# A decoder layer on one core: unit 0's dependent state operations, done between VectorE's group operations or by GpSimd

## The chip, the cores and the metric

The kernel runs on one core of one Trainium2 chip. The time is device microseconds of one execution of the whole program. Inputs and outputs lie in the chip's memory, all arithmetic is float32.

## The reference, cut

A decoder layer over x of shape (4, 512, 128), with layer norms after each of three parts: a state-space mixer, a cross attention to a context of 154 tokens, and a mixture of 15 experts with a shared one. Only the mixer matters here. Its core is a recurrence over 512 steps for each of 32 heads, with 32 states of 8 channels each and two state tensors z and s:

```python
def step(carry, inp):
    z, s = carry
    u_t, dt_t, k_t, Bz_t, Bx_t, Cz_t, Cx_t = inp
    dtE = dt_t[:, :, None, None]
    S = 1.0 / (1.0 + dt_t[..., None] * k_t[..., None] + (dt_t * dt_t)[..., None] * A)
    z = S[..., None] * (z - dtE * A[None, :, :, None] * s + dtE * (Bz_t[..., None] * u_t[:, :, None, :]))
    s = s + dtE * z + dtE * (Bx_t[..., None] * u_t[:, :, None, :])
    y = jnp.einsum('bhn,bhnd->bhd', Cz_t, z) + jnp.einsum('bhn,bhnd->bhd', Cx_t, s)
    return ((z, s), y)
...
y = (y + skip * value) * jax.nn.silu(gate)
return jnp.einsum('bti,oi->bto', y, W_out)
```

## The kernel before

A loop runs over the four sequences. One iteration has two blocks: the mixer, and then cross attention with the experts. Each engine has its own program in each block, written out by hand, and the engines meet through counting semaphores: `then_inc` counts an operation when it is done, `wait_ge` holds the engine's queue until a count is reached. Nothing is reordered: an engine does its operations in the order of its code.

In the mixer the 512 steps are cut into 16 chunks (`NC`) of 32 steps. The 32 heads are eight groups of four heads (`g` = 0 to 7), with 4 x 32 states on the 128 partitions and the groups are two units (`u` = 0, 1) of four groups. For every group VectorE does this, in this order (the line numbers are those of the profile):

- `normalise(g, BZ)`, L1364: a 128x512 product with one input in PSUM;
- `keys(g)`: L1388 and L1389 (16 elements), L1390 and L1394 (about 1024 elements), L1401 and L1403 (512 elements with strides), all from SBUF;
- `normalise(g, CX)`, L1364 again;
- `queries(g)`: L1413, L1416, L1420, L1425, each 1024 elements from SBUF;
- `mask(g - 1)`, L1434: 128x512 with one input in PSUM.

TensorE transposes the keys (`kt`), multiplies keys and queries within each chunk (`attend`, L895, which starts when the queries are done) and sums each chunk's input to the states (`chunk_inputs`, L911). ScalarE copies this to `dX` (`drain_dx`, L1126).

The states at the chunks' borders come from `chain(u, k)`, a strictly dependent row of 44 small operations (`CHAIN_STEPS`) for each unit: `moved` = state + dX (L1345, 64 elements a partition), `turned` = transition matrix `phi` times `moved` (L1347, 128 elements), new state `Xh` = the sum of its halves (L1352, 64 elements). Each waits for the one before it through the semaphore `state_steps`. Unit 0's chain needs the dX of groups 0 to 3. The helper `beside(g)` puts up to two of its operations behind most of VectorE's operations of groups 4 to 6 (and of group 4's queries), so that the waits of one row fall into the work of the other. Unit 1's chain runs on VectorE without company, after group 7, the head convolution and the last mask; it needs the last dX and ScalarE's last spread of unit 0.

ScalarE spreads the finished states into blocks for TensorE (`spread(u, b)`, L1138): `spread(0, 0)` and `spread(0, 1)` behind its work for group 6, `spread(0, 2)` and `spread(0, 3)` behind that for group 7. They wait for 8, 20, 32 and 44 steps of unit 0's chain, and `drain_dx(7)` stands behind the last.

GpSimd has little to do in this block: two operations for each unit that make `phi` (L1261, L1268, 256 elements), and then, once group 6's queries are done, a memset of the borders of `v_pad` (L1280). VectorE's head convolution for the next sequence (`head_conv`, L459 and L462, eight operations, between group 7 and the last mask) waits for this memset. In the other block GpSimd scales the experts' second weights (L1530, 17 operations).

Of the kernel before, what the change touches and what calls it, by code (L numbers as in the profile page):

```python
# [22 lines left out]
NC = T // L  # L23
HG = 4
G = H // HG
UG = 4
# [84 lines left out]
def build(nc, xT, x, ctxT, WinT, Wbc, WoutT, skip, A_log, dtb, cw, cb, Wq, bq, Wk, bk, Wv, bv,  # L111
# [8 lines left out]
    with ctx:  # L120
# [620 lines left out]
        with nc.Fori(0, B, hint_back_edge=True) as b:  # L741

            with nc.Block() as block:  # L743
# [510 lines left out]

                @block.gpsimd
                def _(pool):
# [20 lines left out]
                    for u in range(U):  # L1277
                        transitions(u)
                    pool.wait_ge(main_steps, MAIN_STEPS * (UG + 3))
# [3 lines left out]
                def _(dve):  # L1283
# [49 lines left out]
                    def chain(u, k):  # L1333

                        ch, part = divmod(k, 3)
                        last = slice(u * M, (u + 1) * M)
                        if k == 1:
                            dve.wait_ge(dx_done, UG * (u + 1))
                            dve.wait_ge(phi_done, 2 * (u + 1))
                            if u:  # L1340
                                dve.wait_ge(xbd_done, HG * (NC // SPREAD))
                        else:
                            dve.wait_ge(state_steps, made(state_steps))
                        if part == 0:
                            ins = dve.tensor_tensor(moved, Xh[:, ch], dX(u)[:, ch], ALU.add)  # L1345
                        elif part == 1:
                            ins = dve.tensor_tensor(  # L1347
                                turned, phi[:, :, last].rearrange("p (a j) (g c) -> p a j g c", a=2, g=UG)[:, :, :, :, ch]
                                .unsqueeze(4).to_broadcast([128, 2, 2, UG, DH]),
                                (moved if ch else dX(u)[:, 0]).unsqueeze(1).to_broadcast([128, 2, 2, UG, DH]), ALU.mult)  # L1350
                        else:
                            ins = dve.tensor_tensor(Xh[:, ch + 1], turned[:, :, 0], turned[:, :, 1], ALU.add)  # L1352
                        ins.then_inc(state_steps, one(state_steps))

                    def beside(g, count=2):

                        while g >= UG and count and made(state_steps) < CHAIN_STEPS:
                            count -= 1
                            chain(0, made(state_steps) + 1)

# [19 lines left out]
                    def keys(g):  # L1380
# [11 lines left out]
                        if g > UG:  # L1392
# [3 lines left out]
                        if g > UG:  # L1396
                            beside(g)
# [9 lines left out]
                    def queries(g):  # L1407
# [7 lines left out]
                        beside(g)  # L1415
                        dve.tensor_tensor(lanes2(2, g), lanes2(2, g), both(r[:, CX, :]),  # L1416
                                          ALU.mult).then_inc(main_steps, one(main_steps))
                        beside(g)
# [3 lines left out]
                        beside(g)  # L1422
# [5 lines left out]
                        beside(g)  # L1428
# [12 lines left out]
                    for u in range(U):  # L1441
                        if u == 0:
                            inverse_norms(0)
                        for g in range(u * UG, (u + 1) * UG):
                            if g == UG:
                                own_inputs(1)
                            normalise(g, BZ)
                            if g > UG:
                                beside(g)
# [4 lines left out]
                            if g > UG:  # L1454
                                beside(g)
                            if g == 0:
                                own_inputs(0)
                            queries(g)
                            if g:
                                mask(g - 1)  # L1460
                                beside(g)
# [26 lines left out]
                    for k in range(1, CHAIN_STEPS + 1):  # L1488
                        chain(1, k)
# [328 lines left out]
```

## Time and profile before

| | us |
|---|---|
| median of three runs | 1226.8 |
| the three runs | 1223.46, 2666.44, 1226.8 |
| profiled execution, its own time | 1234.29 |
| its span, first to last instruction | 1230.1 |
| mean granted TensorE clock | 0.781 of full speed |

| engine | busy us | share of the span | instructions |
|---|---|---|---|
| TensorE, matmuls | 952.5 | 77% | 16076 |
| TensorE, weight loads | 579.3 | 47% | 16076 |
| VectorE | 980.3 | 80% | 2159 |
| ScalarE | 545.8 | 44% | 1109 |
| GpSimd | 49.8 | 4% | 93 |

The profile names the engines PE (matmuls), PEld (weight loads), DVE (VectorE), ACT (ScalarE), POOL (GpSimd) and SP (SyncE, which only issues transfers). A row of a timeline gives the start and the duration in us, the engine, the line of the kernel, the operation, what it writes and reads with partitions x elements, and in brackets the idle time of the engine before it and who ended that. The span holds a preparation of 75 us and four iterations of about 290 us. The mixer of the first iteration runs from 75 to 290.

### The profile page before, as it was taken

The page shows a single profiled execution, that of the slowest core. Times are in us where ns is not written, and L with a number is a line of the kernel's source. Part 1 is how long each engine was busy: PE and PEld are TensorE (multiplying, and loading weights), DVE is VectorE, ACT ScalarE, POOL GpSimd, SP SyncE. Part 2 cuts the span into 40 slices and gives each one's busy share as a digit, 9 for nine tenths or more (in the row PEclk, how much of TensorE's full clock was granted, in tenths as well). Part 3 has the DMA queues.
Part 4 walks back from the last instruction along what each step waited for, and adds up shares of the span by engine and source line. Part 5 has one row for each costly group of instructions (what it writes and reads, how often), then busy time and mean ns, then how long its engine had stood idle before and what let it go on. Part 6 is the DMA issues. An engine that isn't in the chain of part 4 may idle for free. (4 is left out here: it accounts for less than half of the span.)

```text
span 1230.1 us, 37705 instructions
## 1 busy us (share of the span) xinstructions
PE 952.5 (77%) x16076; PEld 579.3 (47%) x16076; DVE 980.3 (80%) x2159; ACT 545.8 (44%) x1109; POOL 49.8 (4%) x93
## 2 busy tenths in 40 slices
PE   2049997767969997867896998776797989776797
PEld 0013455455643355545562355545564345555654
DVE  6977867997789666898698786798788886799778
ACT  2335543544436542464435544354434554254533
POOL 0000100000100100000200010000100010000020
PEclk7559995666989897576698988665698999566789
DMA  5642114105503105100902212310641210510360
GB/s 149 150 103 75 36 36 91 35 4 156 127 22 68 35 20 118 42 3 22 262 1 50 58 35 51 87 24 4 181 101 30 61 35 20 122 37 5 131 152 9
DMA packets 54896, 84.51 MB, mean 69 GB/s; under 512 B 27249, under 2 KB 34866, under 8 KB 51026
## 3 DMA queue, kind: packets, MB, share of 16 engines
q1 hardware_dynamic: 53154, 79.71, 25.5%
q10 hardware_dynamic: 1584, 2.43, 0.9%
q8 instruction: 131, 2.15, 0.8%
q14 instruction: 27, 0.22, 0.1%
HBM read 71.34 MB, written 3.37 MB: 61 GB/s over the span
## 5 line engine op out<-in xcount | busy, mean ns | idle before, releaser
L804 PE MATMUL bank<-vP,wbc_sb 128*128 128x512 f32 x256 | 150.8, 673 | 99.1 <-PEq L738 61.1
L895 PE MATMUL bank<-NT,kappa_sb 32*32 32x32 f32 x8192 | 130.4, 229 | 80.4 <-issue 61.3
L895 PEld LDWEIGHTS bank<-NT,kappa_sb 32*32 32x32 f32 x8192 | 120.5, 133 | 117.7 <-issue 90.2
L805 PE MATMUL bank<-vP,wbc_sb 128*128 128x512 f32 x256 | 140.8, 633 | 0.0
L536 DVE TENSOR_TENSOR prod<-NT,coef 128x256 f32<-128x256 f32 x279 | 118.6, 425 | 8.5 <-PEq L743 1.3
L544 DVE TENSOR_TENSOR NT<-NT,prod 128x256 f32<-128x256 f32 x279 | 118.8, 426 | 8.2
L804 PEld LDWEIGHTS bank<-vP,wbc_sb 128*128 128x128 f32 x256 | 45.9, 203 | 154.3 <-issue 132.2
L1645 ACT ACTIVATE room<-bank,um_sb 128x512 f32<-128x512 f32 x68 | 46.6, 686 | 112.3 <-PE bank L1575 112.3
L830 PE MATMUL bank<-rn,rn_pick_sb 32*128 32x256 f32 x256 | 79.4, 521 | 9.6 <-DVE rn L1326 8.4
L805 PEld LDWEIGHTS bank<-vP,wbc_sb 128*128 128x128 f32 x256 | 52.7, 206 | 69.0 <-issue 69.0
L1603 PEld LDWEIGHTS bank<-NT,room 128*128 128x128 f32 x480 | 62.7, 191 | 27.6 <-issue 26.8
L1575 PE MATMUL bank<-prod,NT 128*128 128x512 f32 x136 | 74.1, 628 | 0.0
L1579 PE MATMUL bank<-prod,NT 128*128 128x512 f32 x136 | 72.5, 616 | 0.0
L1721 DVE SCALAR_TENSOR_TENSOR room<-bank,room 128x128 f32<-128x128 f32 x240 | 67.5, 344 | 2.5
L1712 DVE SCALAR_TENSOR_TENSOR room<-bank,um_sb,room 128x512 f32<-128x512 f32 x68 | 50.8, 747 | 22.1 <-PE bank L1579 21.3
L1603 PE MATMUL bank<-NT,room 128*128 128x128 f32 x480 | 63.7, 276 | 0.0
L1138 ACT ACTIVATE NT<-Xh,own_sb 128x256 f32<-128x256 f32 (+1 forms) x128 | 51.1, 485 | 9.2 <-DVE Xh L1352 9.2
L870 PE MATMUL bank<-eye_sb,kappa_sb 128*128 128x128 f32 x256 | 49.8, 342 | 5.8 <-DVE kappa_sb L1403 5.7
L830 PEld LDWEIGHTS bank<-rn,rn_pick_sb 32*128 32x128 f32 x256 | 33.2, 225 | 42.4 <-issue 17.4
L1094 ACT ACTIVATE room<-bank 128x512 f32<-128x512 f32 x40 | 23.8, 595 | 62.9 <-PE bank L805 62.9
L934 PE MATMUL bank<-NT 128*32 128x32 f32 x1920 | 33.3, 237 | 19.5 <-issue 19.5
L1126 ACT ACTIVATE dX_sb<-bank 128x256 f32<-128x256 f32 x16 | 6.2, 388 | 92.8 <-PE bank L911 92.8
(217 smaller groups left out, 1712.4 us busy)
## 6 DMA issues: line engine op xcount, KB each, us to landing
coef<-scr_coef SPq DMA_DIRECT2D x72, 256.0 KB, 8.4
wbc_sb<-in_Wbc SPq DMA_DIRECT2D x34, 512.0 KB, 3.7
winv<-scr_rate SPq DMA_DIRECT2D x20, 512.0 KB, 18.2
room<-u_tok SPq DMA_DIRECT2D x128, 64.0 KB, 2.4
NT<-in_fc1T SPq DMA_DIRECT2D x8, 1024.0 KB, 6.7
NT<-in_fc2T SPq DMA_DIRECT2D x4, 896.0 KB, 8.0
coef<-scr_coef ACTq DMA_DIRECT2D x8, 256.0 KB, 5.5
vP<-in_xT SPq DMA_DIRECT2D x8, 256.0 KB, 4.0
```

The costliest lines, as they stand in the source:

```text
L536: dve.tensor_tensor(step_a, NT[:, 2:4, past].unsqueeze(1).to_broadcast([128, 2, 2, M]), coef[:, :, now].unsqueeze(2).to_broadcast([128, 2, ...
L544: dve.tensor_tensor(NT[:, :, now].rearrange("p (r j) m -> p r j m", r=2), NT[:, 0:2, past].unsqueeze(1).to_broadcast([128, 2, 2, M]), step ...
L804: pe.matmul(o[:, :], wbc_sb[:, slot, c, 0, :], vP[:, 0, :], start=True, stop=False)
L805: pe.matmul(o[:, :], wbc_sb[:, slot, c, 1, :], vP[:, 1, :], start=False, stop=True).then_inc(a_full, 1)
L830: ins = pe.matmul(bank[:, half * TH:half * TH + TH], weights, moving, start=True, stop=True)
L895: last = pe.matmul(o[r, ch * L:ch * L + L], kappa[r, :], q[r, :], start=(j == 0), stop=(j == 1))
L1138: act.activation(x_blocks(u, b)[:, (first - SPREAD * b) * 2 * UG:, h, :], Xh[:, first:SPREAD * b + SPREAD].rearrange("p n j g d -> p (n j ...
L1575: pe.matmul(P[4 + i % 2][:, :], fc1_sb(e)[:, 128:256], x2T, start=True, stop=True).then_inc(hg_full, 1)
L1579: pe.matmul(P[6 + i % 2][:, :], fc1_sb(e)[:, 0:128], x2T, start=True, stop=True).then_inc(hx_full, 1)
L1603: last = pe.matmul(P[e % 2][:, t * 128:t * 128 + 128], act_a[:, i % 2, t * 128:t * 128 + 128], fc2_sb(e), start=True, stop=True)
L1712: dve.scalar_tensor_tensor(out=act_a[:, i % 2, :], in0=P[6 + i % 2][:, :], scalar=fb_sb[:, e, 1:2], in1=ga[:, i % 2, :], op0=ALU.add, op1= ...
L1721: dve.scalar_tensor_tensor(out=acc[:, t, :], in0=P[e % 2][:, t * 128:t * 128 + 128], scalar=comb[:, t, e:e + 1], in1=acc[:, t, :], op0=ALU ...
```

## The change

`chain` takes the engine as its first argument and moves ahead of the programs of GpSimd and VectorE. All 44 operations of unit 0's chain are now in GpSimd's program, one behind the other, between the making of `phi` and the memset of `v_pad`. `beside` and its calls between VectorE's operations are gone. Unit 1's chain is as before, on VectorE. The operations themselves, their tiles and their waits are the same.

```diff
+                def chain(engine, u, k):
+
+                    ch, part = divmod(k, 3)
+                    last = slice(u * M, (u + 1) * M)
+                    if k == 1:
+                        engine.wait_ge(dx_done, UG * (u + 1))
+                        engine.wait_ge(phi_done, 2 * (u + 1))
+                        if u:
+                            engine.wait_ge(xbd_done, HG * (NC // SPREAD))
+                    else:
+                        engine.wait_ge(state_steps, made(state_steps))
+                    if part == 0:
+                        ins = engine.tensor_tensor(moved, Xh[:, ch], dX(u)[:, ch], ALU.add)
...
                     for u in range(U):
                         transitions(u)
+                    for k in range(1, CHAIN_STEPS + 1):
+                        chain(pool, 0, k)
+                    assert made(state_steps) == CHAIN_STEPS
                     pool.wait_ge(main_steps, MAIN_STEPS * (UG + 3))
                     pool.memset(v_pad[:, :, 0:3], 0.0).then_inc(pad_zeros, 1)
...
-                    def beside(g, count=2):
-
-                        while g >= UG and count and made(state_steps) < CHAIN_STEPS:
-                            count -= 1
-                            chain(0, made(state_steps) + 1)
...
                         dve.tensor_tensor(lanes2(0, g), lanes2(0, g), both(r[:, CZ, :]),
                                           ALU.mult).then_inc(main_steps, one(main_steps))
-                        beside(g)
                         dve.tensor_tensor(lanes2(2, g), lanes2(2, g), both(r[:, CX, :]),
                                           ALU.mult).then_inc(main_steps, one(main_steps))
-                        beside(g)
...
                     for k in range(1, CHAIN_STEPS + 1):
-                        chain(1, k)
+                        chain(dve, 1, k)
```

VectorE's program at group 4's queries and the start of group 5, before (`coef` and `room` hold the raw projections, `NT` the queries):

```order
L1413 TENSOR_TENSOR NT<-NT,room 128x2x32x16
L1347 TENSOR_TENSOR moved_sb<-phi,dX_sb 128x128
L1352 TENSOR_TENSOR Xh<-moved_sb 128x64
L1416 TENSOR_TENSOR NT<-NT,room 128x2x32x16
L1345 TENSOR_TENSOR moved_sb<-Xh,dX_sb 128x64
L1347 TENSOR_TENSOR moved_sb<-phi,moved_sb 128x128
L1420 TENSOR_TENSOR NT<-NT 128x2x32x16
L1352 TENSOR_TENSOR Xh<-moved_sb 128x64
L1345 TENSOR_TENSOR moved_sb<-Xh,dX_sb 128x64
L1425 TENSOR_TENSOR NT<-NT,winv 128x2x32x16
```

The same place of VectorE's program in the changed kernel, on to group 5's first product:

```order
L1406 TENSOR_TENSOR NT<-NT,room 128x2x32x16
L1408 TENSOR_TENSOR NT<-NT,room 128x2x32x16
L1411 TENSOR_TENSOR NT<-NT 128x2x32x16
L1415 TENSOR_TENSOR NT<-NT,winv 128x2x32x16
L1423 TENSOR_TENSOR winv<-bank,causal_sb 128x512
L1361 TENSOR_TENSOR coef<-coef,bank 128x512
```

The four operations of the queries now follow one another directly; the small ones are gone from between them. GpSimd's program for this block, before, with the pair that makes `phi` for each unit and the memset:

```order
L1261 TENSOR_TENSOR phi<-NT,winv 128x4x64
L1268 TENSOR_TENSOR phi<-phi,dt_last 128x4x64
L1261 TENSOR_TENSOR phi<-NT,winv 128x4x64
L1268 TENSOR_TENSOR phi<-phi,dt_last 128x4x64
L1280 MEMSET raw_sb 128x2x3
```

GpSimd's program in the changed kernel, from the second pair to the end of the chain's second round:

```order
L1283 TENSOR_TENSOR phi<-NT,winv 128x4x64
L1290 TENSOR_TENSOR phi<-phi,dt_last 128x4x64
L1269 TENSOR_TENSOR moved_sb<-phi,dX_sb 128x128
L1274 TENSOR_TENSOR Xh<-moved_sb 128x64
L1267 TENSOR_TENSOR moved_sb<-Xh,dX_sb 128x64
L1269 TENSOR_TENSOR moved_sb<-phi,moved_sb 128x128
L1274 TENSOR_TENSOR Xh<-moved_sb 128x64
```

The round of three lines goes on until 44 operations are made, and the memset (now L1305) comes behind the last of them.

## Rows read from the trace of the kernel before

**Rows 1.** Windows view: us, busy of PE, PEld, DVE, ACT, POOL; clock, DMA, GB/s

```profile
204.70:258.60 53.90, 39.70 (x1435) 28.60 (x1436) 52.41 (x99) 30.66 (x83) 0.10 (x1) 0.69 0.10 23
```

**Rows 2.** Waits of VectorE in the same stretch: total us, times, longest

```profile
DVE moved_sb L1347 <- ACT wbc_sb L1126: 0.2, 1, 0.2
```

**Rows 3.** Timeline of VectorE, first iteration: start us, us, engine, line

```profile
205.54 1.23 DVE L1413 TENSOR_TENSOR NT<-NT,room 128x1024 f32<-128x1024 f32 x1
...
212.93 0.68 DVE L1364 TENSOR_TENSOR coef<-coef,bank 128x512 f32<-128x512 f32 x1
...
227.37 0.68 DVE L1364 TENSOR_TENSOR raw_sb<-raw_sb,bank 128x512 f32<-128x512 f32 x1
...
241.40 0.68 DVE L1364 TENSOR_TENSOR raw_sb<-raw_sb,bank 128x512 f32<-128x512 f32 x1
...
242.28 1.22 DVE L1390 TENSOR_TENSOR prod<-NT,raw_sb 128x1024 f32<-128x1024 f32 x1
...
245.61 1.12 DVE L1403 TENSOR_TENSOR kappa_sb<-prod 128x512 f32<-128x512 f32 x1
...
247.34 1.22 DVE L1413 TENSOR_TENSOR NT<-NT,raw_sb 128x1024 f32<-128x1024 f32 x1
...
251.07 1.22 DVE L1425 TENSOR_TENSOR NT<-NT,winv 128x1024 f32<-128x1024 f32 x1
252.21 0.68 DVE L1434 TENSOR_TENSOR winv<-bank,causal_sb 128x512 f32<-128x512 f32 x1
252.81 1.00 DVE L459 TENSOR_SCALAR raw_sb<-raw_sb,cw_sb,cb_sb 128x512 f32<-128x512 f32 x2
...
258.58 0.29 DVE L1347 TENSOR_TENSOR moved_sb<-phi,wbc_sb 128x128 f32<-128x128 f32 x1 [0.20 <-ACT wbc_sb L1126]
```

**Rows 4.** Timeline of GpSimd, first iteration

```profile
130.46 0.99 POOL L1261 TENSOR_TENSOR phi<-NT,winv 128x256 f32<-128x256 f32 x1 [129.62 <-ACT winv L1145]
131.53 1.31 POOL L1268 TENSOR_TENSOR phi<-phi,dt_last 128x256 f32<-128x256 f32 x1
134.11 1.27 POOL L1261 TENSOR_TENSOR phi<-NT,winv 128x256 f32<-128x256 f32 x1 [1.26 <-ACT winv L1145]
135.45 1.60 POOL L1268 TENSOR_TENSOR phi<-phi,dt_last 128x256 f32<-128x256 f32 x1
240.48 0.10 POOL L1280 MEMSET raw_sb<- 128x6 f32 x1 [103.43 <-DVE NT L1425]
```

**Rows 5.** Timeline of VectorE while those four ran

```profile
129.94 1.05 DVE L1401 TENSOR_TENSOR kappa_sb<-prod 128x512 f32<-128x512 f32 x1
130.83 1.53 DVE L1403 TENSOR_TENSOR kappa_sb<-prod 128x512 f32<-128x512 f32 x1
132.22 0.67 DVE L1364 TENSOR_TENSOR raw_sb<-raw_sb,bank 128x512 f32<-128x512 f32 x1
...
133.56 1.22 DVE L1413 TENSOR_TENSOR NT<-NT,raw_sb 128x1024 f32<-128x1024 f32 x1
134.71 1.75 DVE L1416 TENSOR_TENSOR NT<-NT,raw_sb 128x1024 f32<-128x1024 f32 x1
136.49 1.64 DVE L1420 TENSOR_TENSOR NT<-NT 128x1024 f32<-128x1024 f32 x1
```

**Rows 6.** GpSimd's short operations, duration ns min/median/max

```profile
L1530 POOL TENSOR_SCALAR NT<-NT,um_sb x68: 364/372/610, 305.9 to 1175.2; 128x128 f32<-128x128 f32 x68
```

**Rows 7.** Timeline of TensorE, starts of two attend steps

```profile
225.98 2.02 PE L895 MATMUL bank<-NT,kappa_sb 32*32 32x32 f32 x128 [2.33 <-DVE NT L1425]
...
252.35 3.27 PE L895 MATMUL bank<-NT,kappa_sb 32*32 32x32 f32 x216 [2.74 <-DVE NT L1425]
```

**Rows 8.** Timeline of ScalarE

```profile
205.73 0.38 ACT L1126 ACTIVATE dX_sb<-bank 128x256 f32<-128x256 f32 x1 [15.71 <-PE bank L911]
...
251.05 3.31 ACT L1138 ACTIVATE NT<-Xh,own_sb 128x256 f32<-128x256 f32 x8
258.16 0.38 ACT L1126 ACTIVATE wbc_sb<-bank 128x256 f32<-128x256 f32 x1 [3.81 <-PE bank L911]
```

More of the change, by code:

```diff
@@ L1253, in _ @@
                                    ACT.Copy).then_inc(qkv_done, 1)
+                def chain(engine, u, k):
[10 more added lines that the diff above has]
+                        ins = engine.tensor_tensor(moved, Xh[:, ch], dX(u)[:, ch], ALU.add)
+                    elif part == 1:
+                        ins = engine.tensor_tensor(
+                            turned, phi[:, :, last].rearrange("p (a j) (g c) -> p a j g c", a=2, g=UG)[:, :, :, :, ch]
+                            .unsqueeze(4).to_broadcast([128, 2, 2, UG, DH]),
+                            (moved if ch else dX(u)[:, 0]).unsqueeze(1).to_broadcast([128, 2, 2, UG, DH]), ALU.mult)
+                    else:
+                        ins = engine.tensor_tensor(Xh[:, ch + 1], turned[:, :, 0], turned[:, :, 1], ALU.add)
+                    ins.then_inc(state_steps, one(state_steps))
                 @block.gpsimd
@@ L1331, in inverse_norms @@
                         assert made(rn_steps) == RN_STEPS * (u + 1)
[L1333 to L1353, printed above, removed]
-                    def beside(g, count=2):
-                        while g >= UG and count and made(state_steps) < CHAIN_STEPS:
-                            count -= 1
-                            chain(0, made(state_steps) + 1)
                     def normalise(g, c):
@@ L1414, in queries @@
                                           ALU.mult).then_inc(main_steps, one(main_steps))
-                        beside(g)
                         dve.tensor_tensor(lanes2(2, g), lanes2(2, g), both(r[:, CX, :]),
                                           ALU.mult).then_inc(main_steps, one(main_steps))
-                        beside(g)
                         dve.wait_ge(main_steps, made(main_steps))
@@ L1421, in queries @@
                                           ALU.add).then_inc(main_steps, one(main_steps))
-                        beside(g)
                         dve.wait_ge(inv_done, g // UG + 1)
@@ L1427, in queries @@
                                           ALU.mult).then_inc(main_steps, one(main_steps))
-                        beside(g)
                         assert made(main_steps) == MAIN_STEPS * (g + 1)
@@ L1447, in _ @@
                             normalise(g, BZ)
-                            if g > UG:
-                                beside(g)
                             keys(g)
@@ L1453, in _ @@
                             normalise(g, CX)
-                            if g > UG:
-                                beside(g)
                             if g == 0:
@@ L1460, in _ @@
                                 mask(g - 1)
-                                beside(g)
                     assert made(state_steps) == CHAIN_STEPS
```

2 lines of the change are left out of this document (removed).

## The prediction

> **What bounds the kernel now.** I read the page first: VectorE is busy 80% of the span and TensorE 77%, so neither alone is the bound and the stage in question has to be looked at by itself. The change touches the second half of each sequence's mixing stage, where VectorE works on groups 4 to 7 and runs unit 0's chain of states between its group operations. The windows view of that stretch in the first iteration has VectorE busy 52.41 of 53.90 us, TensorE 39.70 at a granted clock of 0.69, ScalarE 30.66, and GpSimd 0.10 [rows 1]. The list of waits has one wait of VectorE inside it, 0.2 us at its very end [rows 2]. So VectorE bounds this stretch, and what is taken off it there counts in full as long as the next engine keeps up. TensorE is the next: it sat idle 2.33 and 2.74 us before the attend steps of groups 5 and 7, both times until VectorE's L1425 was done [rows 7]. That is room for a VectorE that is some 2 us faster per group.
>
> **What the removal is worth.** The 44 chain operations per iteration are 128x64 and 128x128 additions and products (0.29 us is the longer kind on VectorE [rows 3]), and they partly overlap their neighbours, so I take their cost by difference. From the first L1364 of a group to that of the next: group 5 takes 227.37 - 212.93 = 14.44 us, group 6 takes 241.40 - 227.37 = 14.03, and group 7, which has no chain operation in it, 252.81 - 241.40 = 11.41 [rows 3]. For group 4 only the queries are concerned: 212.93 - 205.54 = 7.39 against group 7's 252.81 - 247.34 = 5.47. The removal is worth 3.03 + 2.62 + 1.92 = **7.57 us an iteration**, 30 us over four iterations, if nothing took its place.
>
> **What the addition costs VectorE.** The trace has four GpSimd additions or products with two inputs in each iteration, of 256 elements each, all while VectorE is at work [rows 4]. The rows of VectorE beside them show what happens [rows 5]. GpSimd's four started at 130.46, 131.53, 134.11, 135.45 and ended at 131.45, 132.84, 135.38, 137.05. The VectorE operations running when they started ended at 130.99, 132.36, 134.79, 136.46. Each GpSimd operation ended 0.46 to 0.59 us after the VectorE operation it had started in: it waits for that one to end, then does its reading. And VectorE's next operation, if it has two SBUF inputs, waits in turn: L1403 took 1.53 us where its like L1401 took 1.05 (+0.48), L1416 1.75 where L1413 took 1.23 (+0.52), L1420 1.64 (+0.41). L1364, which has one input in PSUM, took 0.67 and paid nothing. So the two engines alternate. The price of 256 elements is 0.41 to 0.52, mean 0.47; in proportion to elements, 64 cost 0.12 and 128 cost 0.24, a round of three (64, 128, 64) 0.48, mean 0.16 each.
>
> How many of the 44 are paid for? In a group VectorE has eight operations with two SBUF inputs (L1390, L1394, L1401, L1403, L1413, L1416, L1420, L1425); six of them are followed by another such. That is 3 in group 4 and 6 each in groups 5, 6, 7: 21. 21 x 0.16 = **3.4 us an iteration**. Bounds: from nothing up to GpSimd's whole operation each time. The shortest whole one in the trace is 0.364 us, a product of 128 elements with one tensor input [rows 6]; at 0.42 for the mean operation (below, without the hand-over) it is 21 x 0.42 = 8.8 us. I take the proportional value, because it is read from the same kind of operation.
>
> On this the Trainium skill, "SBUF — State Buffer", section "Who interferes with whom", states that a VectorE instruction with two SBUF inputs contends with a GpSimd instruction that reads SBUF, by an exclusive lock that is held for the full instruction. The trace agrees with the alternation; it has the added 0.41 to 0.52 us where the GpSimd operations lasted 0.99 to 1.60. By the page's rule taken word for word the price would be the upper bound, 8.8 us, and the removal would be more than paid back.
>
> **How long GpSimd's chain takes.** This is the term that decides. From 0.364 for 128 elements and one input, and 0.47 for 256 elements' two inputs (0.0018 an element), I get 0.364 less half of 0.24 plus 0.24, about 0.48, for 128 elements with two inputs, and 0.36 for 64. To each comes the hand-over between dependent operations: 131.45 to 131.53, 0.08 us [rows 4]. That makes 0.44, 0.56, 0.44: 1.44 a round, 0.48 an operation, 0.5 rounded. Undisturbed, 44 of them are 22 us, and a chain from 206.1, when ScalarE has written the last of unit 0's inputs [rows 8], would be over at 228. But GpSimd gets in only when a VectorE operation with two inputs ends, one GpSimd operation for each. The windows between are where VectorE has PSUM inputs: from the end of L1425 to the next L1390, 0.60 + 0.88 - 0.08 = 1.40 us (L1434 to L459 and L1364 to L1390, start to start, less the overlap of 252.29 and 252.21), room for 2 more; and from L1403's end, 246.73, to L1413, 247.34, room for 1 more [rows 3]. So 8 + 2 + 1 = 11 a group, and 4 + 2 = 6 in group 4. After groups 4, 5, 6 that is 6, 17, 28; in group 7 the 37th starts when L1425 ends. Eight operations are left from there, 8 x 0.5 = 4.0 us.
>
> **What is late next.** Behind the chain in GpSimd's queue stands the memset of v_pad's borders. It ran at 240.48, 12 us before it was needed [rows 4]; now it comes after the chain. VectorE's head convolution (L459) waits for it, and behind L459 stand the last mask, unit 1's chain and everything after. Let E be the end of group 7's L1425: 252.29 before, E' = 252.29 - 7.57 + 3.4 = 248.1 after. Chain over at 252.1, memset (0.10) and a hand-over, so L459 starts at about 252.3; it started at 252.81. **Of 7.57 us gained, 3.4 goes to the alternation and 3.7 to this wait; 0.5 us an iteration is left, 2 us in all.** ScalarE's last two spreads took 3.31 us from 251.05, the last of them 1.65; it can start at 252.1 and ends at 253.8, before 254.36 as now, and the unit's last dX at 258.16 came from TensorE, whose attend step starts with E' and so is early [rows 7, 8]. GpSimd issues no DMA, and SyncE waits for none of the chain. Unit 1's chain stays on VectorE as it was.
>
> The sum: 1234.3 us of the profiled execution less 2 is 1232.3; that execution lies 7.5 us above the median of the three runs shown, 1226.8, so the forecast on that scale is **1225 us**.
>
> **The rivals.**
> *The wait comes off (faster).* If GpSimd gets one more operation into each group (12; its next one arrives after 3 x 0.5 = 1.5 us in a window of 1.40), 7 + 12 + 12 = 31 are done after group 6 and the 40th starts when L1425 ends: 5 x 0.5 + 0.2 = 2.7 us left. With the price at half (21 x 0.08 = 1.7), E' is 246.4, L459 starts at 249.1, 3.7 us earlier an iteration: 15 us, 1212. Were there no waiting for VectorE at all, the chain would be over at 228 and the gain 7.57 - 3.4 = 4.2, 17 us, 1210. For it: the windows are close calls. Against: all four rows of GpSimd end by VectorE's end, not by their own length.
> *The lock for the whole instruction (slower).* Price 8.8, E' = 253.5, and the chain's rest: L459 at 257.7, 4.9 us later an iteration, 20 us: 1246. It decides when 21 prices exceed 7.57 - 3.7, that is 0.18 us each. Against: L1403, L1416 and L1420 paid 0.41 to 0.52 beside operations of 0.99 to 1.60.
> *GpSimd's small operations are slower than their size says (slower).* Of 64 or 128 elements with two inputs no row exists; whole operations of 256 took 0.99 and more. At 0.8 us each, only 1 goes into the long window and 0 into the short: 5, 14, 23, then the 31st starts at L1425's end. 14 x 0.8 + 0.2 = 11.4 after E' = 248.1, L459 at 259.5, 6.7 us later an iteration: 27 us, 1254.
> [...]
>
> **How the numbers follow.** The sum as worked out (within 8 us of 1225): 0.50. The wait off or the price small: 0.23, a small part of it past 2%. The lock for the whole instruction: 0.12. Slow small operations: 0.15, more than half of it past 2%. The range reaches from a little under the fast case to the whole lock: 1207 to 1248. Faster by over 2% (under 1202; about what a measurement of this kernel can tell from no change): 0.05. Within 2%: 0.82. Slower by over 2% (over 1251): 0.13.
>
> **What would show each step.** VectorE from group 5's first L1364 to group 6's: 11.41 + 6 x 0.16 = 12.4 us; 11.4 would say no price, 14 the whole lock. GpSimd's chain: 44 operations, 11 a group, durations about 1.2 where VectorE has two inputs and 0.4 in the windows, total 46 us. An idle time of about 3.7 us before L459, put down to GpSimd. If the chain ends before group 7's queries do, the last step is wrong and the time is near 1211; if that wait is over 8 us, the small operations were mis-sized. A shift in stages without a chain would be none of this.

## The result and the profile after

| | before | after |
|---|---|---|
| median of four runs each | 1226.94 us | 1211.12 us |
| lowest and highest of the changed kernel's four runs | | 1208.58 to 1215.32 us |
| ratio, 95% interval | | 0.987 [0.9831, 0.991] |
| profiled execution, its span | 1234.3, 1230.1 us | 1211.13, 1207.8 us |
| busy in the span: VectorE, TensorE, GpSimd | 80%, 77%, 4% | 79%, 79%, 15% |

The ratio is that of the fast runs alone: one of the four before took 2666.44 us and is left out of it. The changed kernel is 16 us faster, 0.9 to 1.7%. That is inside the forecast's range, but it is not its likeliest case (1225 within 8 us, to which 0.50 was given): it is where the rival "the wait comes off" had put it (1210 to 1212, given 0.23). A second comparison of the same kernel (the experiment after_again below) gave 0.9844 [0.9804, 0.9885].

Line numbers of the changed kernel: the product with the normaliser is L1361 (L1364 before), the keys L1387 to L1396, the queries L1406 to L1415 (L1413 to L1425 before), the mask L1423 (L1434), the chain L1267 (sum, 64 elements), L1269 (product, 128) and L1274 (sum, 64), the memset of v_pad's borders L1305 (L1280).

The windows view of the stretch that [rows 1] shows of before (columns as there):

```profile
204.58:255.02 50.44, 42.90 (x1435) 30.23 (x1432) 47.25 (x54) 30.21 (x83) 37.24 (x45) 0.67 0.10 24
```

From the same operation to the same, 204.76 to 258.58 before, the stretch is 3.38 us shorter in the first iteration (the window of [rows 1] is 0.08 us wider than that). VectorE has the 44 operations of the chain less and is idle for 3.2 us where it was idle for 1.5. TensorE has the same 1435 matrix products, at a granted clock of 0.67 (0.69 before), and they fill 42.90 of 50.44 us; before, 39.70 of 53.90. GpSimd went from 0.10 to 37.24.

The timeline of VectorE in the first iteration, the rows that answer to [rows 2, 3]:

```profile
206.50 1.45 DVE L1408 TENSOR_TENSOR NT<-NT,room 128x1024 f32<-128x1024 f32 x1
207.98 1.22 DVE L1411 TENSOR_TENSOR NT<-NT 128x1024 f32<-128x1024 f32 x1
...
211.06 0.68 DVE L1361 TENSOR_TENSOR coef<-coef,bank 128x512 f32<-128x512 f32 x1
...
224.40 0.69 DVE L1361 TENSOR_TENSOR raw_sb<-raw_sb,bank 128x512 f32<-128x512 f32 x1 [1.05 <-PE bank L830]
...
236.63 0.69 DVE L1361 TENSOR_TENSOR raw_sb<-raw_sb,bank 128x512 f32<-128x512 f32 x1
...
244.07 1.34 DVE L1408 TENSOR_TENSOR NT<-NT,raw_sb 128x1024 f32<-128x1024 f32 x1
245.44 1.34 DVE L1411 TENSOR_TENSOR NT<-NT 128x1024 f32<-128x1024 f32 x1
246.88 1.23 DVE L1415 TENSOR_TENSOR NT<-NT,winv 128x1024 f32<-128x1024 f32 x1
...
248.63 1.00 DVE L459 TENSOR_SCALAR raw_sb<-raw_sb,cw_sb,cb_sb 128x512 f32<-128x512 f32 x2
```

L459 follows the mask at once: the forecast wait of 3.7 us is not there. One that was not forecast is, 1.05 us for TensorE at 224.40, ahead of group 6. From L1361 of one group to that of the next, group 5 takes 13.34 us and group 6 12.23; from there to L459, group 7 takes 12.00 (14.44, 14.03, 11.41 before [rows 3]).

TensorE's timeline ahead of that wait. L830 makes the products that L1361 needs, and the last of them ends at 224.29:

```profile
219.83 1.12 PE L870 MATMUL bank<-eye_sb,kappa_sb 128*128 128x128 f32 x4
220.88 1.22 PE L830 MATMUL bank<-rn,rn_pick_sb 32*128 32x256 f32 x4
222.03 1.11 PE L870 MATMUL bank<-eye_sb,kappa_sb 128*128 128x128 f32 x4
223.07 1.22 PE L830 MATMUL bank<-rn,rn_pick_sb 32*128 32x256 f32 x4
```

From 219.83 on TensorE goes from one step to the next without a pause, and VectorE waits for the last of them.

The timeline of GpSimd, where [rows 4] has one memset:

```profile
206.39 0.48 POOL L1269 TENSOR_TENSOR moved_sb<-phi,dX_sb 128x128 f32<-128x128 f32 x1 [68.21 <-ACT dX_sb L1126]
206.95 1.18 POOL L1274 TENSOR_TENSOR Xh<-moved_sb 128x64 f32<-128x64 f32 x1
...
210.90 0.32 POOL L1274 TENSOR_TENSOR Xh<-moved_sb 128x64 f32<-128x64 f32 x1
211.30 0.32 POOL L1267 TENSOR_TENSOR moved_sb<-Xh,dX_sb 128x64 f32<-128x64 f32 x1
211.70 0.43 POOL L1269 TENSOR_TENSOR moved_sb<-phi,moved_sb 128x128 f32<-128x128 f32 x1
...
216.96 0.32 POOL L1267 TENSOR_TENSOR moved_sb<-Xh,dX_sb 128x64 f32<-128x64 f32 x1
217.36 0.43 POOL L1269 TENSOR_TENSOR moved_sb<-phi,moved_sb 128x128 f32<-128x128 f32 x1
...
245.78 1.18 POOL L1274 TENSOR_TENSOR Xh<-moved_sb 128x64 f32<-128x64 f32 x1
246.90 0.10 POOL L1305 MEMSET raw_sb<- 128x6 f32 x1
```

Read the second column. Beside VectorE operations with two SBUF inputs a step mostly takes 1.18 to 1.36 us (0.88 to 1.15 beside the shorter L1394 and L1396), one for each of theirs, and ends some 0.2 us after the VectorE operation in which it began: the step of 206.95 ends at 208.13, VectorE's L1408 had ended at 207.95. While VectorE is at the mask and L1361, with one input in PSUM, the steps have their own length, 0.32 and 0.43. Three of them fit into the window between groups (210.90 to 212.13) and two into that between keys and queries (216.96 to 217.79); the prediction had two and one. The chain is over at 246.96, 1.15 us before group 7's queries end (248.11) and 1.7 before L459. In iterations 2 to 4 the memset starts at 526.07, 808.61 and 1089.65 and L459 at 533.13, 812.86 and 1095.74.

One line's instructions over the whole execution, for two of the chain's lines on GpSimd (duration in ns, min/median/max):

```profile
L1267 POOL TENSOR_TENSOR moved_sb<-Xh,dX_sb x56: 317/322/1372, 208.2 to 1086.4; 128x64 f32<-128x64 f32 x56
L1269 POOL TENSOR_TENSOR moved_sb<-phi,moved_sb x56: 425/429/1454, 209.5 to 1087.6; 128x128 f32<-128x128 f32 x56
```

With the hand-over of 0.08 us (210.90 + 0.32 to 211.30) an undisturbed step is 0.40, 0.51, 0.40: 0.44 in the mean.

The waits of VectorE for the products that fill the normaliser's banks (total us, times, longest), after and then before:

```profile
DVE coef L1361 <- PE bank L830: 37.2, 11, 4.4
DVE raw_sb L1361 <- PE bank L830: 22.7, 10, 4.1
...
DVE room L1361 <- PE bank L830: 16.3, 6, 5.0
...
DVE wbc_sb L1466 <- PE bank L934: 9.5, 4, 2.7
```

```profile
DVE coef L1364 <- PE bank L830: 28.9, 8, 4.4
DVE room L1364 <- PE bank L830: 25.3, 8, 7.0
...
DVE raw_sb L1364 <- PE bank L830: 13.2, 6, 2.9
DVE wbc_sb L1482 <- PE bank L934: 12.3, 4, 3.5
```

For the normaliser's products that is 76.2 us in 27 waits against 67.4 in 22. Seven of the 27 lie ahead of groups 5, 6 and 7, where before had none: 1.05 in iteration 1, then 2.71 + 2.17, 1.29 + 1.86, 2.71 + 1.62, 13.4 us in all.

**The balance** from group 4's L1361 to L459 over the four iterations: before 48.05 + 50.31 + 48.03 + 48.06 = 194.45 us, after 44.05 + 47.08 + 45.59 + 46.73 = 183.45. Two rows of VectorE before, beside [rows 3]:

```profile
204.76 0.69 DVE L1364 TENSOR_TENSOR room<-room,bank 128x512 f32<-128x512 f32 x1 [6.40 <-PE bank L830]
...
496.70 0.29 DVE L1347 TENSOR_TENSOR moved_sb<-phi,dX_sb 128x128 f32<-128x128 f32 x1 [2.23 <-ACT dX_sb L1126]
```

The same stretch with no chain operation in it, put together from them and [rows 3], is 0.78 (204.76 to 205.54) + 5.47 + 3 x 11.41 = 40.48, four times that 161.9. So VectorE gave up 32.5 us (4 x 7.57, and the wait of 2.23 in iteration 2), and 21.5 came back: 13.4 as waits for TensorE, and the 8.1 that remain I put down to GpSimd's reads; e1_write_only tests that. **32.5 - 13.4 - 8.1 = 11.0 us** is left at L459. Up to unit 1's chain it is 9.9 (218.6 to 208.7), and from there to the cross-attention's first operation 4.9 more (146.2 to 141.3). Together 14.8, of the 15.8 us that the timed runs show. The profiles' spans differ by 22.3; the other 7.4 us of that lie in groups 0 to 4, whose code is the same in both, and where the kernels below take between 308.8 and 321.5 us in no relation to what they change. I count none of them. These are sums of one execution each; after_again shows below how far another one of the same kernel lies from them.

On ScalarE, the rows that answer to [rows 8]:

```profile
247.54 3.31 ACT L1138 ACTIVATE NT<-Xh,own_sb 128x256 f32<-128x256 f32 x8
254.60 0.38 ACT L1126 ACTIVATE wbc_sb<-bank 128x256 f32<-128x256 f32 x1 [3.75 <-PE bank L911]
```

The last spreads start at 247.54 and the last dX comes at 254.60, 3.5 and 3.6 us earlier than before. The chain on GpSimd holds up neither.

### The profile page after: what moved, and what is told of

Its sections match the earlier page's. It is cut to its first block and busy times, and to the rows that moved or that the text cites. A ratio compares the mean times of both kernels' runs of the same rounds, so it can differ in the third digit from the quotient of the medians.

```text
span 1207.8 us, 37705 instructions
## 1 busy us (share of the span) xinstructions
PE 959.8 (79%) x16076; PEld 583.2 (48%) x16076; DVE 956.9 (79%) x1983; ACT 544.9 (45%) x1109; POOL 185.7 (15%) x269
## 5 line engine op out<-in xcount | busy, mean ns | idle before, releaser
L804 PE MATMUL bank<-vP,wbc_sb 128*128 128x512 f32 x256 | 153.2, 683 | 98.0 <-PEq L738 61.3
L805 PE MATMUL bank<-vP,wbc_sb 128*128 128x512 f32 x256 | 142.6, 641 | 0.0
L830 PE MATMUL bank<-rn,rn_pick_sb 32*128 32x256 f32 x256 | 82.9, 543 | 9.6 <-DVE rn L1351 8.4
L1283 POOL TENSOR_TENSOR phi<-NT,winv 128x256 f32<-128x256 f32 x8 | 10.2, 1272 | 453.2 <-ACT winv L1145 453.2
L1514 POOL TENSOR_SCALAR NT<-NT,um_sb 128x128 f32<-128x128 f32 x68 | 28.1, 434 | 217.7 <-DMA NT<-in_fc2T 217.7
L830 PEld LDWEIGHTS bank<-rn,rn_pick_sb 32*128 32x128 f32 x256 | 34.5, 234 | 44.0 <-issue 18.3
```

The costliest lines, as they stand in the source:

```text
L804: pe.matmul(o[:, :], wbc_sb[:, slot, c, 0, :], vP[:, 0, :], start=True, stop=False)
L805: pe.matmul(o[:, :], wbc_sb[:, slot, c, 1, :], vP[:, 1, :], start=False, stop=True).then_inc(a_full, 1)
L830: ins = pe.matmul(bank[:, half * TH:half * TH + TH], weights, moving, start=True, stop=True)
```

## The experiments

The theory after the result: VectorE's relief is real, the wait behind GpSimd's chain came off because its steps are a little shorter than forecast, and what was left over went to TensorE, which has no time to spare in groups 5 to 7. Rivals: the price of the reads is what ate the gain; the waits for TensorE are a matter of where its products stand in its order; the wait behind the chain was never a danger.

**e1_write_only.** The same number of GpSimd instructions in the same places, but none of them reads. Unit 0's states are left out of the computation.

```diff
-                    if part == 0:
+                    if u == 0:
+                        ins = engine.memset(moved_sb[:, 0:64] if part == 0 else moved_sb[:, 64:192] if part == 1
+                                            else Xh[:, ch + 1]..., 0.0)
+                    elif part == 0:
```

> Unit 0's 44 operations on GpSimd are memsets of the same sizes (64 and 128 elements), one behind the other as before, so they only write and read nothing; the states of unit 0 are left out. Theory: VectorE pays for GpSimd's reading alone, 2.45 us an iteration in the changed kernel (group 7 from its first L1361 to L459 is 12.00 us, 11.41 without a price). Then group 7 falls to about 11.4, VectorE's L1408 to 1.22 us, and the time by up to 10 us to 1201 to 1207; what is missing from 10 must show as VectorE waiting more for TensorE. Rival, the price is of any work on GpSimd or has another cause: group 7 stays at 12.0 and the time at 1211.

Measured 1208.72 us, ratio 0.9844 [0.9809, 0.988]. The timelines of VectorE and GpSimd at the start of the chain:

```profile
206.10 1.22 DVE L1414 TENSOR_TENSOR NT<-NT 128x1024 f32<-128x1024 f32 x1
...
210.32 0.69 DVE L1364 TENSOR_TENSOR coef<-coef,bank 128x512 f32<-128x512 f32 x1 [1.06 <-PE bank L830]
...
212.35 1.18 DVE L1392 TENSOR_TENSOR prod<-NT,coef 128x992 f32<-128x992 f32 x1
```

```profile
206.37 0.20 POOL L1267 MEMSET moved_sb<- 128x128 f32 x1 [71.25 <-ACT dX_sb L1126]
206.63 0.15 POOL L1267 MEMSET Xh<- 128x64 f32 x1
```

Writes do not wait for VectorE's reads (0.15 and 0.20 us each, beside an operation of 1.22) and cost VectorE nothing: L1392 takes 1.18 us, where the same operation took 1.30 beside a read (213.21 in the changed kernel). The whole run of memsets was over by 216.3, so from group 6 on nothing stood beside VectorE; group 7 took 11.36 us. To L459 the four iterations took 173.8 us, 9.7 less than in the changed kernel. Its waits for TensorE are 11.2 us, 2.2 less than there, and the other 7.5 are the reads' price; above 161.9 and its waits this kernel has 0.6 us left. Yet the time is the changed kernel's within the intervals, above the 1201 to 1207 that were expected, and what is missing did not come as more waits for TensorE in these groups, as the expectation had it. Of the 9.7 us, 2.5 were lost between unit 1's chain and the cross-attention (143.9 against 141.3), and groups 0 to 4, whose code is the same, took 2.9 longer. Even a chain that costs VectorE nothing at all does not bring the 30 us: the price alone was not what ate the gain.

**e2_longer_chain.** Each 128-element product on GpSimd is made twice, the second time after the first: 15 steps more.

```diff
+                    if u == 0 and part == 1:
+                        ins.then_inc(again, one(again))
+                        engine.wait_ge(again, made(again))
+                        ins = engine.tensor_tensor(turned, ..., ALU.mult)
                     ins.then_inc(state_steps, one(state_steps))
```

> Each 128x128 product of unit 0's chain on GpSimd is made twice, the second waiting for the first: 59 operations where there were 44, the result is the same. Theory: the wait that the prediction put before L459 exists as soon as the chain outlasts group 7's queries; in the changed kernel the chain ended 1.7 (first iteration) to 7 us ahead of L459. 15 more operations at 0.51 us each undisturbed, or about 1 us beside VectorE, bring an idle time of VectorE before L459 of 3 to 6 us an iteration, and 1223 to 1235 us. Rival, nothing hangs on the chain's end: only the price of 15 more readings, 15 x 0.12 x 4 = 7 us at most, 1211 to 1218, and no idle time before L459.

Measured 1222.26 us, 0.9937 [0.9911, 0.9964], just under the expected 1223. VectorE at L460 (L459 of the changed kernel):

```profile
254.18 1.00 DVE L460 TENSOR_SCALAR raw_sb<-raw_sb,cw_sb,cb_sb 128x512 f32<-128x512 f32 x2 [7.49 <-POOL raw_sb L1313]
```

The wait that the prediction described is a real trap: 7.49, 6.18, 5.69 and 6.18 us in the four iterations (3 to 6 were expected), at the very place, behind the very memset. It needed 15 steps more, though: in the changed kernel the chain is just short enough. Up to unit 1's chain the kernel lost 20.0 us against the changed one (228.7 against 208.7), but between there and the cross-attention it got 8.4 back (132.9 against 141.3): TensorE had gone ahead with the outputs while VectorE stood still, and VectorE has no wait for L935, the outputs, in this kernel. A wait of VectorE at L459 is thus not worth its full length, and the prediction had taken it at full length.

**e3_longer_own_memset.** The same longer chain, and the memset made by VectorE just before L459, so that nothing behind GpSimd's chain is waited for there.

```diff
-                    pool.wait_ge(main_steps, MAIN_STEPS * (UG + 3))
-                    pool.memset(v_pad[:, :, 0:3], 0.0).then_inc(pad_zeros, 1)
...
+                    dve.memset(v_pad[:, :, 0:3], 0.0).then_inc(pad_zeros, 1)
                     dve.wait_ge(main_steps, made(main_steps))
```

> As the run with 59 operations, but the memset of v_pad's borders is VectorE's own, ahead of its head convolution, and not behind the chain on GpSimd. Theory: the wait goes through the memset's place in GpSimd's queue; without it VectorE goes on with the convolution (5 us of work) while the chain ends, and what is left is ScalarE's last spread, which has to come before the last dX: 0 to 2 us an iteration, 1213 to 1222. Rival, the chain's end is needed at once by another way (the spreads): the same time as the run with 59 operations.

Measured 1216.83 us, 0.9914 [0.9877, 0.995]. L460 followed at once (247.82), but ScalarE's and VectorE's timelines show the second path:

```profile
256.03 1.71 ACT L1139 ACTIVATE NT<-Xh,own_sb 128x256 f32<-128x256 f32 x4 [9.19 <-POOL Xh L1275]
```

```profile
258.03 0.29 DVE L1270 TENSOR_TENSOR moved_sb<-phi,wbc_sb 128x128 f32<-128x128 f32 x1 [3.92 <-ACT wbc_sb L1127]
```

The last spread waits for the last state, the last dX stands behind it in ScalarE's queue, and unit 1's chain needs that dX. The waits of 25.5 us behind the memset are gone, but of the 20.0 us lost in e2 the memset's place made only 6; the other 14 (222.65 - 208.7), 3.5 an iteration, stayed, where 0 to 2 were expected. I had under-priced this path.

**after_again.** The changed kernel unaltered, profiled once more beside other kernels.

> The changed kernel once more, beside the other three on one chip. Both theories: 0.987 of the kernel before, about 16 us less, within the interval of the first measurement (0.983 to 0.991).

Measured 1209.76 us, 0.9844 [0.9804, 0.9885]. The waits for TensorE ahead of groups 5 to 7 fell otherwise, 1.71 | 1.82 + 0.67 | none | 0.74 + 1.83 us, 6.8 in all where the first profile of the same kernel has 13.4, and all of VectorE's waits for L830 before L1361 come to 66.5 us, no more than the 67.4 of before. Iteration 3, which had none, has this in VectorE's timeline:

```profile
807.34 1.26 DVE L1415 TENSOR_TENSOR NT<-NT,winv 128x1024 f32<-128x1024 f32 x1
...
810.26 1.01 DVE L459 TENSOR_SCALAR raw_sb<-raw_sb,cw_sb,cb_sb 128x512 f32<-128x512 f32 x2 [1.06 <-POOL raw_sb L1305]
```

This is the forecast wait, at 1.06 us where 3.7 stood in the sum. The windows view of iterations 3 and 4, from group 4's L1361 to unit 1's chain, shows what else is particular to iteration 3 (columns as in [rows 1]):

```profile
766.80:815.75 48.95, 37.51 (x1435) 27.94 (x1432) 46.50 (x54) 30.42 (x83) 38.52 (x45) 0.78 0.11 25
1043.63:1095.60 51.97, 43.17 (x1435) 30.46 (x1431) 46.96 (x54) 30.21 (x83) 34.56 (x45) 0.63 0.10 24
```

Of the four it had the highest granted clock, 0.78, the least busy time of TensorE, 37.51 us, and the shortest stretch. The two kinds of wait replace each other: while VectorE waits for TensorE, GpSimd runs undisturbed (in the changed kernel's first profile six steps from 223.01 to 225.56, at 0.32 to 0.43 us), and so catches up.

**e5_cast_early.** TensorE's products for group 6's first normaliser are put ahead of its chunk inputs for group 4.

```diff
                     attend(4)
+                    rn_cast(6, BZ, 0)
+                    rn_cast(6, BZ, 1)
                     chunk_inputs(4)
...
-                    kt_and_cast(5)
+                    kt(5, 0)
+                    rn_cast(6, CX, 0)
+                    kt(5, 1)
+                    rn_cast(6, CX, 1)
```

> TensorE makes group 6's first cast (both halves) ahead of group 4's chunk inputs and not after group 5's key transposes; the rest is the changed kernel. In the changed kernel VectorE waited for such casts in group 5 or 6 for 1.05 us and more an iteration, and for L830 in all 76.2 us where it was 67.4. Theory, the order on TensorE holds VectorE up there: the wait before group 6's first L1361 goes and the time falls by 3 to 5 us to about 1207. Rival, TensorE itself is full in that stretch: the wait comes back at the next cast or at the attend step, and the time stays within 1.5 us of 1211.

Measured 1211.5 us, 0.9864 [0.9827, 0.99]. Group 6's L1366 starts at 222.64 without a wait. VectorE's timeline at the start of group 7:

```profile
236.97 0.69 DVE L1366 TENSOR_TENSOR raw_sb<-raw_sb,bank 128x512 f32<-128x512 f32 x1 [2.37 <-PE bank L830]
```

The wait ahead of group 6 went, and one of 2.37 us stands ahead of group 7; over the four iterations the waits ahead of groups 5 to 7 are 11.9 us. That speaks for TensorE's amount of work, not for the place of one product.

**e7_gates_late.** The gates' products are taken out of group 5 on TensorE and put behind the last chunk inputs, where VectorE is at the head convolution; ScalarE drains them later too.

```diff
-                    attend(5, 0, NC // 2)
-                    gate(0)
-                    attend(5, NC // 2, NC)
-                    gate(1)
+                    attend(5)
...
                     chunk_inputs(7)
+                    gate(0)
+                    gate(1)
```

> TensorE's two gate products (4.2 us at the low clock) are taken out of group 5's attend step and made after group 7's chunk inputs; ScalarE drains them after its first spread of unit 1. The rest is the changed kernel. In the changed kernel VectorE waits for L830 before groups 5 and 6, 13.4 us in four iterations. Theory, TensorE is what VectorE ran into when it became faster: these waits shrink by 1 to 3 us an iteration, the stage up to unit 1's chain gets shorter by as much, and the time falls to 1203 to 1209 if TensorE has room later. Rival: TensorE is as tight after group 7, and the time stays at 1211 or rises by up to 4 us, with VectorE waiting before L1458 or L1466 for as much.

Measured 1209.22 us, 0.9857 [0.9821, 0.9893]. The waits of groups 5 to 7 shrank to 0.30 | 1.32 | 1.19 | 0 us, and the stretch up to unit 1's chain to 199.07 us from after_again's 203.0. But from there to the cross-attention it took 145.8 us where after_again took 141.5. The list of waits has new and larger ones there (9.4 us for L934 and none for L830 in after_again):

```profile
DVE wbc_sb L1465 <- PE bank L934: 11.3, 4, 3.0
...
DVE wbc_sb L1457 <- PE bank L830: 2.8, 3, 1.0
...
DVE raw_sb L459 <- POOL raw_sb L1304: 1.7, 2, 1.1
```

So the waits within groups 5 to 7 do go with TensorE's work, 4.2 us an iteration of which was taken away, but this work was not hidden behind group 7 either, and the time stayed where it was. And with fewer waits for TensorE the wait behind GpSimd's chain shows again, twice.

**e4_unit1_too.** Unit 1's chain goes to GpSimd as well, behind the memset.

```diff
                     pool.memset(v_pad[:, :, 0:3], 0.0).then_inc(pad_zeros, 1)
+                    for k in range(1, CHAIN_STEPS + 1):
+                        chain(pool, 1, k)
...
-                    for k in range(1, CHAIN_STEPS + 1):
-                        chain(dve, 1, k)
```

> Unit 1's chain is made by GpSimd too, behind the memset. Theory: a chain is worth moving only where VectorE has other work. Undisturbed, GpSimd takes 0.44 us an operation (0.32 for 64 elements, 0.43 for 128, 0.08 hand-over), 19.2 us for 44, where VectorE took 12.3 us with nothing beside it; the end of the chain is followed by ScalarE's spreads and TensorE's outputs. So 4 to 7 us an iteration are lost: 1227 to 1239 us. Rival: what VectorE now does meanwhile (the skip and gate products, 2.8 us, and the first steps of the next recurrence) makes up for it: within 4 us of 1211.

Measured 1211.68 us, 0.9868 [0.9822, 0.9914]: not slower, against what I had expected. VectorE and TensorE behind unit 1's last inputs:

```profile
266.58 0.69 DVE L1459 TENSOR_TENSOR wbc_sb<-wbc_sb,bank 128x512 f32<-128x512 f32 x1 [12.90 <-PE bank L830]
```

```profile
264.06 3.84 PE L830 MATMUL bank<-rn,chan_sb 32*128 32x256 f32 x8
```

The chain took GpSimd 20.4 us (253.82 to 274.2) where it takes VectorE 12.4, and VectorE had nothing else to do but wait 12.90 us for TensorE. Behind group 7 TensorE's outputs set the pace, and unit 1's chain had some 8 us of slack that I had not seen: from group 4's product to the cross-attention this kernel takes 347.3 us, between the changed kernel's two profiles (350.0 and 344.5).

**e6_reads_beside.** The kernel before, with VectorE keeping both chains; GpSimd makes 44 operations of the same shapes from unit 0's inputs into a spare tile that nothing else reads.

```diff
+                    pool.wait_ge(dx_done, UG)
+                    for k in range(1, CHAIN_STEPS + 1):
...
+                            ins = pool.tensor_tensor(a_row, c_row, dX(0)[:, ch], ALU.add)
...
+                        ins.then_inc(spare_steps, one(spare_steps))
                     pool.wait_ge(main_steps, MAIN_STEPS * (UG + 3))
```

> The kernel before, with VectorE making unit 0's chain between its group operations as ever, and GpSimd making 44 operations of the same shapes, with the same waits, on inputs that it may read and into a tile that nobody reads. Theory: this shows the price alone: L1416 and its like go from 1.22 to 1.34 or 1.45 us, the group with no chain in it (group 7) from 11.41 to 12 us, and the stage from group 4's queries to unit 1's chain grows by 2.5 to 5 us an iteration, 10 to 20 us in all: 1.008 to 1.016 of the kernel before. Rival, reading by GpSimd costs VectorE nothing where its queue is full: 1.000.

Measured 1249.91 us, 1.0188 [1.0142, 1.0233]: 22 to 23 us slower than before, more than the 10 to 20 that were expected. Windows of the stretch, and VectorE in it:

```profile
202.38:261.86 59.48, 43.45 (x1435) 30.67 (x1432) 57.45 (x99) 30.89 (x83) 30.87 (x45) 0.61 0.09 21
```

```profile
204.30 0.52 DVE L1367 TENSOR_TENSOR moved_sb<-phi,dX_sb 128x128 f32<-128x128 f32 x1
...
205.07 1.21 DVE L1436 TENSOR_TENSOR NT<-NT,room 128x1024 f32<-128x1024 f32 x1
206.21 0.34 DVE L1365 TENSOR_TENSOR moved_sb<-Xh,dX_sb 128x64 f32<-128x64 f32 x1
```

The four stretches up to unit 1's chain grew by 22.9 us (218.64 to 241.54), 5.7 an iteration, and the time by as much. Here the price is alone, and it is all on VectorE's path. The group operations are not stretched (1.21 at 205.07); the short operation behind them pays, 0.52 for 0.29 and 0.34 for 0.22. There are more VectorE operations to pay, so it comes to almost three times what the changed kernel pays (8.1 / 4 = 2.0 an iteration). My expectation of 12 us for group 7 missed: GpSimd was done at 238.3 there, and the group took 11.43.

**The same sums for each kernel**, four iterations, in us. The price is what is left of the time to L459 above 161.9 and the waits (for TensorE, and of 1.1 and 1.7 us for GpSimd in after_again and e7).

| | to L459 | waits for TensorE, groups 5 to 7 | price | to the cross-attention | timed median |
|---|---|---|---|---|---|
| changed kernel, first profile | 183.45 | 13.4 | 8.1 | 350.0 | 1211.12 |
| the same, after_again | 178.09 | 6.8 | 8.3 | 344.5 | 1209.76 |
| e1_write_only | 173.76 | 11.2 | 0.6 | 342.5 | 1208.72 |
| e5_cast_early | 181.85 | 11.9 | 8.0 | 350.4 | 1211.5 |
| e7_gates_late | 174.61 | 2.8 | 8.2 | 344.9 | 1209.22 |
| e4_unit1_too | 179.16 | 7.1 | 10.2 | 347.3 | 1211.68 |

The kernel before took 194.45 and 364.8. The price is 8.0 to 8.3 us in four of the five traces in which GpSimd makes the 44 operations of unit 0's chain (10.2 in e4, which stays unexplained) and gone where it does not read: it is shown. The waits for TensorE are shown too, and e7 shows that they go with its work, but their size is not a fixed one: two executions of one kernel differ by a factor of two in it and by 5.5 us in the whole stage, and e1, e4, e5 and e7 all lie within 2.1 us of that span. No run shows that the time would fall if these waits alone went.

## Why the prediction was right in part and wrong in part

**VectorE bounds the stretch** [rows 1, 2]: right for the kernel before; e6 shows it from the other side, where 22.9 us added to VectorE's stretch became 22 to 23 us of time.

**The removal is worth 7.57 us an iteration:** right. Group 7 in e1, with nothing beside it, takes 11.36 to 11.45, and with 7.57 the balance of e1 closes within 0.6 us over four iterations.

**The price:** its rate was right, 0.12 us for 64 elements and 0.24 for 128. The rows of after have L1408 at 1.34 beside a step of 64 and 1.45 beside one of 128, where it takes 1.22 alone: 0.12 and 0.23. The count was too high: L1411 needs the result of L1408, starts only when that has ended, and paid nothing beside a step of 64 elements (1.22 at 207.98) and 0.12 beside one of 128 (1.34 at 245.44). That GpSimd reads in part in that pause is my reading; no run separates it. Measured 2.5 us in the first iteration and 8.1 over four, where the sum had 3.4 and 13.6. Group 5, forecast at 12.4, took 13.34, 12.29 without its wait for TensorE, and group 6 took 12.23. (One of the rows behind the rate was misread by a little: L1403 takes 1.12 us alone [rows 3], so beside GpSimd's read it paid 0.41, not 0.48.)

On the rule of the Trainium skill, "SBUF — State Buffer", section "Who interferes with whom", that the lock is held for the full instruction: the engines do take turns, but not for that long. A GpSimd step started at 230.66 and lasted 0.32 us; VectorE's L1406 started at 230.71, when 0.27 of it was left, and took 1.35, 0.12 more than alone. L1408 at 206.50 paid 0.23 for a step of 0.48. What VectorE pays goes by the elements read, not by how long the instruction lasts. The measurement decides; the price of 8.8 us an iteration by that rule did not come.

**GpSimd's chain and the wait of 3.7 us before L459: a step that failed.** Its mechanism is real, as e2, e7 and iteration 3 of after_again show at 7.49, 0.66 and 1.06 us. The size was off. A step is 0.44 us, not 0.5, and at 0.40 + 0.40 + 0.51 three go into the window between groups where the sum had two (I had called it a close call), and two at times into the other where it had one: 12 or 13 a group, not 11. In iteration 3 of after_again, which has no wait for TensorE in it, GpSimd did 7 steps in group 4, 13 and 12 in the next two and 9 up to the end of group 7's queries, which leaves 3 (from 808.86 to the memset at 810.02) where the sum had 8. Where VectorE waits for TensorE as well, none is left. Undisturbed, the steps themselves take 0.32 and 0.43 us, where I had taken 0.36 and 0.48 from longer operations.

**TensorE has room for a VectorE that is 2 us faster per group: wrong, the other step that failed.** I had read two idle times before attend steps [rows 7] as room, 2.33 and 2.74 us. They were waits for VectorE at one place of a queue. Other work, the products that VectorE's L1361 needs, has its own place there; when VectorE came earlier, those were not done. 13.4 us of new waits came of it in the first profile, 3.4 an iteration, and 6.8 in the second, 1.7 an iteration. The prediction had no such term. e1 keeps them without any price, e5 moves one from group 6 to 7, and e7 takes most of them away and has new ones behind group 7: three edits of three kinds, and times of 1209 to 1212 us that the intervals do not tell apart.

**Why the time is that of the rival all the same:** the rival took 7.57 - 3.4 = 4.2 us an iteration, 17 us, to 1210. What happened in the first profile is 8.1 - 2.0 (price) - 3.4 (TensorE) = 2.7 an iteration at L459, 8.1 being 32.5 / 4, less 0.3 up to unit 1's chain, and another 1.2 an iteration behind its start: of that, VectorE's waits for the outputs (L934) account for 0.7, 12.3 us before and 9.5 after. A price that was 1.4 too high, a wait for TensorE that was left out, and a later gain that was left out came near to cancelling. That the number 1210 to 1212 fits is partly luck.

**The sign that was named** ("if the chain ends before group 7's queries do, the last step is wrong and the time is near 1211") is what the trace shows: 246.96 against 248.11, and 1211.12 us. The chain took 40.6 us (206.39 to 246.96) where 46 was forecast.

**The rivals that did not come:** the lock for the whole instruction, at the price above; slow small operations, at 0.32 and 0.43 us where 0.8 was assumed.

**What stays open:** why the waits for TensorE differ from iteration to iteration of the same program (none to 4.9 us), and so how much of the missing time is theirs. The granted clock has a part in it as after_again's iteration 3 looks, but e1's first iteration had 0.77 and waits of 1.06, 0.32 and 1.38 us, so it doesn't settle it. And why groups 0 to 4 differ by up to 13 us between profiles. No run was aimed at either. No kernel tried here is faster than the changed one beyond the intervals.

## What to carry to other kernels

An idle time of the next engine before one of its steps is not room: ask which of that engine's products the faster engine will want next, where they stand in its queue, and add up its busy time at the clock it is granted there (42.90 of 50.44 us already came with waits). If a chain is moved to GpSimd beside a VectorE that reads SBUF, count its steps by VectorE's operations, one for one, plus what fits into the windows at the steps' own length; a window of 1.40 us for steps of 0.44 to 0.50 should be worked out with both counts before a wait is built on it. And look at what stands behind the chain in the queue: here a memset of 0.10 us holds VectorE up for 5.7 to 7.5 us once the chain is 15 steps longer. Then look for the second path too: with the memset out of the way only 6 of the 20 us lost came back.

A stage whose sum differs by 5.5 us between two executions of one kernel should be read from more than one before a term of a few us is called measured.

## What the runs showed of the hardware that I had not expected

- GpSimd operations with two SBUF inputs of 64 and 128 elements take 0.32 and 0.43 us undisturbed and 0.9 to 1.45 beside a VectorE that reads two SBUF inputs. Memsets of the same size (0.15 and 0.20 us) are not held up and hold nothing up (e1).
- VectorE's short operations pay as much as its long ones: 0.52 for 0.29 and 0.34 to 0.36 for 0.22 us in e6. For a chain of short operations on VectorE that is half again to nearly twice its time.
- A wait of the engine with the most work in a stretch cost less than its length (e2: 20.0 us lost up to unit 1's chain, 8.4 given back before the cross-attention).
- The same 1435 matrix products kept TensorE busy for 37.51 to 43.17 us within one execution, at granted clocks of 0.78 and 0.63.
